# A recommendation tower's opening: diagonal copies and casts moved to ScalarE, later lookup additions, identity products ahead

## The edit

TensorE gets 37 products with the identity at its start, into banks that are written again later. ScalarE takes the casts of the splits of the small tables' rows and of the top weights, placed between its copies of the sums, while VectorE keeps the subtractions. ScalarE also takes the diagonal copies of tiles 0 and 1. The second early lookup stands after sum 15 instead of 17. In every tile the first addition of lookup parts moves from ahead of the diagonal copies to behind the first pair products. ScalarE's `own_weights` are spread between its bank copies.

```diff
+        WARM_FULL = 9
-        LOOK_EARLY = (14, 17)
+        LOOK_EARLY = (14, 15)
         IDS_FIRST = 8
+        SMALL_CASTS, TOP_CASTS = (5, 8, 14), (18, 20, 22)
...
-            sp.wait_ge(top_split, 2 * SPLITS - 1)
+            sp.wait_ge(top_cast, SPLITS)
...
-            def split_small():
-
-                dve.wait_ge(small_rows_loaded, 16)
+            def split_small(n):
+
                 left = small_rows[0:SMALL_PARTS].rearrange("p (x k) -> p x k", k=EMB)
...
+                dve.wait_ge(small_cast, n + 1)
+                nc.vector.tensor_tensor(left, left, small_parts[:, :, n, :], ALU.subtract).then_inc(small_split, 1)
...
+            def split_top(b):
+
+                dve.wait_ge(top_cast, b + 1)
+                nc.vector.tensor_tensor(top1_dense, top1_dense, top_parts[:, b, :],
+                                        ALU.subtract).then_inc(top_split, 1)
...
-                if look and not late_look:
-                    add_parts(i, q, 1, (q + 1) % 2, 0)
                 for h in range(2):
...
-                    for g in range(G):
+                    for g in range(0 if early else G):
                         lanes = slice(EMB * g, EMB * (g + 1))
                         nc.vector.tensor_copy(diag[half % 2][lanes, :, 0:FIELDS, g], x[lanes]).then_inc(half_ready, 1)
...
+                    if look and not late_look and h == 0:
+                        add_parts(i, q, 1, (q + 1) % 2, 0)
...
             find_rows(0, 0, 0, 0, first_onehots)
-            split_small()
-            find_rows(0, 1, 0, 1, second_onehots)
-            split_top()
+            split_small(0)
+            await_ids(0, 1, 0)
+            for a in range(PER8):
+                find_eight(0, 1, 0, 1, a, second_onehots)
+            split_small(1)
+            for a in range(PER10):
+                find_ten(0, 1, 0, 1, a, second_onehots)
+            split_top(0)
+            split_top(1)
...
-            product_tile(0, 0, look=False, find=False)
+            product_tile(0, 0, look=False, find=False, early=True)
...
-            product_tile(0, 1, late_look=True)
+            product_tile(0, 1, late_look=True, early=True)
...
-                pe.wait_ge(small_split, 2 * SPLITS - 1)
+                pe.wait_ge(small_cast, SPLITS)
...
+            def warm_up():
+
+                banks = acc_first + acc_second
+                for n in range(WARM_FULL):
+                    nc.tensor.matmul(banks[n % 4][:, 0:P], identity[:, :], identity[:, :], start=True, stop=True)
+                for parts in (2, 4, 1):
+                    wid = P // parts
+                    for x in range(BANK_STEPS):
+                        for c in range(parts):
+                            nc.tensor.matmul(banks[x % 4][wid * c:wid * (c + 1), 0:FIELDS1 * G],
+                                             identity[:, wid * c:wid * (c + 1)], identity[:, 0:FIELDS1 * G],
+                                             start=True, stop=True)
+
+            warm_up()
             pe.wait_ge(pair_w_ready, 4)
...
+                    if early:
+
+                        pe.wait_ge(diag_early, G * (half + 1))
...
+            def cast_small(n):
+
+                if n == 0:
+                    act.wait_ge(small_rows_loaded, 16)
+                else:
+                    act.wait_ge(small_split, n)
+                nc.scalar.copy(small_parts[:, :, n, :],
+                               small_rows[0:SMALL_PARTS].rearrange("p (x k) -> p x k", k=EMB)).then_inc(small_cast, 1)
+
+            def cast_top(b):
+
+                if b == 0:
+                    act.wait_ge(small_loaded, 16 * SMALL_LOADS)
+                else:
+                    act.wait_ge(top_split, b)
+                nc.scalar.copy(top_parts[:, b, :], top1_dense).then_inc(top_cast, 1)
+
+            def early_diag(q, h):
+
+                act.wait_ge(raw_ready, q + 1)
+                wait_for(act, triples_done, 2 * BANKS_PER_HALF * (2 * q + h - 1))
+                for g in range(G):
+                    lanes = slice(EMB * g, EMB * (g + 1))
+                    nc.scalar.copy(diag[h][lanes, :, 0:FIELDS, g],
+                                   raw[lanes, HALF * h:HALF * (h + 1), :]).then_inc(diag_early, 1)
...
             for j in range(FIELDS):
                 if j == IDS_FIRST:
                     convert_ids(0, 1, 0)
+                if j in SMALL_CASTS:
+                    cast_small(SMALL_CASTS.index(j))
+                if j in TOP_CASTS:
+                    cast_top(TOP_CASTS.index(j))
...
             dense_by_feature()
+            act.wait_ge(diag_ones, 2 * G)
+            for h in range(2):
+                early_diag(0, h)
             convert_ids(0, 2, 0)
             await_sums()
-            for d in range(NB_):
-                own_weights(d)
+            own_weights(0)
             act.wait_ge(dense_w_loaded, 16 * STACK)
             for n in range(BANKS_PER_TILE):
+                own_weights(n + 1)
                 copy_triples(0, n)
             convert_ids(0, 3, 0)
             first_weights_by_feature()
+            early_diag(1, 0)
             second_weights_by_feature()
...
             for r in range(FIRST_RESULTS):
                 copy_result(0, 0, r)
+            early_diag(1, 1)
             for n in range(BANKS_PER_TILE):
```

More of the change, by code:

```diff
@@ L208, in build @@
         diag_ones = sem("diag_ones")
+        diag_early = sem("diag_early")
+        small_cast = sem("small_cast")
+        top_cast = sem("top_cast")
         w2_loaded = [sem(f"w2_loaded{i}") for i in range(len(W2_PARTS) - 1)]
@@ L604, in add_parts, with product_tile @@
                     mybir.AxisListType.X, ALU.add).then_inc(look_added, 1)
-            def product_tile(i, q, look=True, find=True, late_look=False):
+            def product_tile(i, q, look=True, find=True, late_look=False, early=False):
                 dve.wait_ge(gathered[q], i * (16 * LARGE) + 16 * LARGE)
@@ L628, in product_tile @@
                     wait_for(dve, triples_done, i * (2 * BANKS_PER_BLOCK) + 2 * BANKS_PER_HALF * (half - 1))
-                    for g in range(G):
+                    for g in range(0 if early else G):
                         lanes = slice(EMB * g, EMB * (g + 1))
                         nc.vector.tensor_copy(diag[half % 2][lanes, :, 0:FIELDS, g], x[lanes]).then_inc(half_ready, 1)
-                    nc.vector.tensor_copy(dst[:, :, FIRST + CROSS:COLS], x[:, :, A0:C0]).then_inc(half_ready, 1)
+                    nc.vector.tensor_copy(dst[:, :, FIRST + CROSS:COLS], x[:, :, A0:C0]).then_inc(
+                        half_ready, 1 + G * early)
                     for d in range(NB_):
@@ L771, in dense_by_feature, with triple_banks @@
                     ins.then_inc(ring_filled, 1)
-            def triple_banks(i, n):
+            def triple_banks(i, n, early=False):
                 half, s = divmod(n, BANKS_PER_HALF)
@@ L897, in first_tile @@
                 for n in range(BANKS_PER_TILE):
-                    triple_banks(0, n)
+                    triple_banks(0, n, True)
                 first_weights_by_feature()
@@ L913, in second_tile @@
                 for n in range(BANKS_PER_TILE):
-                    triple_banks(0, BANKS_PER_TILE + n)
+                    triple_banks(0, BANKS_PER_TILE + n, True)
                     if n == LOOK8_AFTER:
```

## The program it belongs to

```
def _cin_layer(x_prev, x0, W, b):
    return jnp.einsum('bik,bjk,hij->bhk', x_prev, x0, W) + b[None, :, None]
e = jnp.stack([tbl_0[ids[:, 0]], ..., tbl_25[ids[:, 25]]], axis=1)   # 2048 x 26 x 32
x1 = _cin_layer(e, e, W1, b1)                                        # 128 outputs
x2 = _cin_layer(x1, e, W2, b2)                                       # 128 outputs
z = jnp.sum(jnp.concatenate([x1, x2], axis=1), axis=-1)
h = jnp.concatenate([z, dense_ctx], axis=1)                          # 256 + 16
h = jnp.maximum(h @ W_top1 + b_top1, 0.0)                            # 512
h = jnp.maximum(h @ W_top2 + b_top2, 0.0)                            # 256
y = h @ W_top3
```

## Where the time went without the edit

| | |
|---|---|
| median of 3 runs | 499.07 us (498.67 to 499.08) |
| profiled execution | 499.86 us, span 497.7 us |
| busy share | TensorE 94%, VectorE 75%, GpSimd 67%, ScalarE 40% |
| chain that ended last | TensorE 87%, VectorE 9% |
| first and last start of a transpose on VectorE | 36.4 and 435.6 us |
| VectorE before transposes, idle for gathered rows | 19.3 us in 7 tiles |
| one product `sums` in the chain after the first four | 0.76 us |
| eight one-hot compares of the second tile | 2.53 us, from 21.02 us |
| early lookups start on TensorE | 23.92 and 28.40 us |

### Profiler output for the unedited kernel

One profiled execution on the slowest core, in us unless ns is written; L12 is line 12 of the kernel. 1 busy time (PEld: TensorE's weight loads), 2 busy tenths in 40 slices (PEclk: granted clock), 3 DMA queues, 4 the chain that ended last, 5 costly groups with the idle time before them and its releaser, 6 DMA issues.

```text
span 497.7 us, 12855 instructions
## 1 busy us (share of the span) xinstructions
PE 467.3 (94%) x4720; PEld 445.7 (90%) x4720; DVE 374.9 (75%) x1323; ACT 199.3 (40%) x521; POOL 332.5 (67%) x328
## 2 busy tenths in 40 slices
PE   2994888889999999999999999999999999999997
PEld 1553887879999999999999999999999999999995
DVE  5989999689969797886959595968869595849000
ACT  7648523404334252424242433425242424243432
POOL 6878877777777777777777777777777777500000
PEclk9997989999999999999999999999999999999999
DMA  7511020012121202011121111120201112100000
GB/s 262 197 22 44 13 59 15 13 25 51 23 52 18 56 14 58 13 41 32 25 47 23 49 22 50 18 54 12 60 13 31 41 25 47 22 6 12 7 8 0
DMA packets 22043, 19.64 MB, mean 39 GB/s; under 512 B 7080, under 2 KB 18800, under 8 KB 22016
## 3 DMA queue, kind: packets, MB, share of 16 engines
q1 hardware_dynamic: 11776, 14.04, 8.9%
q0 software_dynamic: 10240, 5.26, 7.3%
HBM read 16.23 MB, written 0.01 MB: 33 GB/s over the span
## 4 chain that ended last, share of the span: by engine, by line
PE 87%; DVE 9%; DMA 1%; issue 1%; ACT 1%; SPq 0%; DVEq 0%; ACTq 0%
PE acc_first L783 22%; PE acc_z L809 18%; PE acc_second L792 15%; PE acc_look L708 6%; PE acc_mlp L869 6%; PE acc_z L818 4%; PE acc_mlp L860 4%; PE acc_mlp L861 3%; DVE late L463 3%; PE acc_mlp L875 2%; PE acc_mlp L734 1%; DMA weights<-in_L_rec_W 1%; DVE pairs L634 1%; DVE diag L631 1%; DVE pairs L650 1%; PE acc_z L837 1%
## 5 line engine op out<-in xcount | busy, mean ns | idle before, releaser
L401 POOL DMA_INDIRECT rows<-in_tbl,ids_all x320 | 331.6, 1036 | 99.3 <-issue 97.2
L783 PE MATMUL acc_first<-diag,pairs 128*127 128x108 f32 x1024 | 139.1, 279 | 9.6 <-DVE pairs L650 9.6
L783 PEld LDWEIGHTS acc_first<-diag,pairs 128*127 128x127 f32 x1024 | 124.7, 193 | 13.9 <-DVE pairs L650 8.0
L792 PE MATMUL acc_second<-diag,pairs 128*89 128x92 f32 x1024 | 102.6, 244 | 0.0
L809 PE MATMUL acc_z<-trip,weights 127*128 127x128 f32 x832 | 98.0, 276 | 1.2 <-ACT weights L975 0.8
L1016 ACT COPY trip<-acc_first 127x432 f32<-127x432 f32 x128 | 66.4, 519 | 80.7 <-PE acc_first L783 78.4
L809 PEld LDWEIGHTS acc_z<-trip,weights 127*128 127x128 f32 x832 | 95.3, 192 | 1.5 <-ACT weights L975 1.0
L792 PEld LDWEIGHTS acc_second<-diag,pairs 128*89 128x89 f32 x1024 | 93.7, 159 | 0.0
L631 DVE COPY diag<-raw 32x416 f32<-32x416 f32 x128 | 71.2, 557 | 26.8 <-PE acc_second L792 23.5
L634 DVE TENSOR_TENSOR pairs<-raw 128x288 f32<-128x288 f32 (+8 forms) x288 | 71.3, 321 | 0.0
L650 DVE TENSOR_TENSOR pairs<-raw 128x288 f32<-128x288 f32 x128 | 56.0, 449 | 0.0
(11 more groups left out here) (101 smaller groups left out, 421.4 us busy)
## 6 DMA issues: line engine op xcount, KB each, us to landing
ids_int<-in_ids_small SPq DMA_DIRECT2D x17, 384.0 KB, 3.6
rows<-in_tbl,ids_all POOLq DMA_INDIRECT x320
gram<-trip SPq DMA_DIRECT2D x112, 8.5 KB
trip<-trip SPq DMA_DIRECT2D x90, 18.0 KB
weights<-in_L_rec_W SPq DMA_DIRECT2D x2, 512.0 KB, 10.1
top<-in_W_top SPq DMA_DIRECT2D x2, 512.0 KB, 10.3
pairs<-in_rows_small SPq DMA_DIRECT2D x1, 800.0 KB, 8.3
trip<-trip SPq DMA_DIRECT2D x32, 8.5 KB
```

The lines of the kernel that those rows point to most:

```text
L401: nc.gpsimd.indirect_dma_start(out=rows[t % 2][:, EMB * f:EMB * (f + 1)], out_offset=None, in_=tables[f], in_offset=bass.IndirectOffsetOnA ...
L783: ins = nc.tensor.matmul(acc_first[n % 2][0:FIRST, FIELDS1 * G * x:FIELDS1 * G * (x + 1)], pairs[half % 2][:, t, 0:FIRST], diag[half % 2][ ...
L792: ins = nc.tensor.matmul(acc_second[n % 2][0:SECOND, SECOND_FIELDS * G * x:SECOND_FIELDS * G * (x + 1)], pairs[half % 2][:, t, FIRST:COLS] ...
```

## Expected

TensorE was taken to bound the kernel after the opening: 6.9 us lost against 4.5 regained, 2.4 later, about 0.5 more at ScalarE, tile 2 near 112.8 instead of 111.84; about +1 us, 500.1 us, range 496.3 to 502.3.

## On the chip

Run time went up by 5.5%.

The changed kernel takes 526.56 us (524.58 to 528.17, 4 runs), against 499.03 us for the kernel before (4 runs beside it): a ratio of 1.0551, 95% interval 1.0512 to 1.0591. It is 5.5% slower, far outside the range of the prediction. The profiled execution took 527.34 us, its span is 525.6 us (497.7 before).

What follows compares the result with a forecast made beforehand.

Steps and rivals of the forecast that it cites:

- TensorE sets the end after the opening: After the opening: TensorE's last wait for VectorE ends at 111.84 us; tile 2's start, predicted near 112.8, decides the time.
- the later addition removes a wait ahead of tile 2: Before tile 2: adding lookup parts later removes VectorE's wait, and VectorE's work is then behind TensorE; no size given.
- The loss through the casts: Opening, ScalarE: casts wait behind ids and sums; early lookups start near 26.5 us, not 23.9; 6.9 us lost.
- The diagonal copies: Tiles 0 and 1: VectorE freed of 4.5 us a tile; ScalarE waits about 0.5 us more before the second weights' copies.
- The wide weights: Opening, tile 0: these weights come 2.4 us later, as 6.9 us is lost and 4.5 got back.
- The warm-up: TensorE's start: it quickens the first sums, but ids and casts hold the path; no size given.
- list of TensorE's waits for VectorE: After the opening: TensorE's only waits for VectorE there end at 45.7, 94.2 and 111.84 us.

## Review

### Why the prediction was wrong

**The main cause was outside what it looked at.** The prediction held that TensorE sets the end after the opening, and so asked only when tile 2 starts; it came to +1 us. That step failed: moving the first addition of lookup parts, in every tile of the loop, was priced only as the wait that it takes away once, and its cost in the loop was put at nothing. The addition empties the bank `acc_look`, which TensorE's lookup in the 1250-row table writes next, after bank 5 (of banks 0 to 7) of the same tile. Put behind the diagonal copies, which themselves wait for TensorE's bank 3, the addition is done about 1.25 us after TensorE wants to go on: twelve waits, 17.0 us, and 2.9 us more from the half clock after the first. With this move alone the kernel took 518.56 us, against 499.26; with all of the change but the move, 509.45 us instead of 526.56; and with the move and that lookup after bank 7 instead of 5, but nothing else of the change, 496.73 us. The chain is a loop: TensorE's bank releases the copies, these hold up the addition, and that holds up TensorE.

**That the later addition removes a wait ahead of tile 2 was right.** Before, VectorE waited 4.97 us for a lookup ahead of the addition in tile 2 (it began at 101.50 us), and TensorE then waited 1.94 us for VectorE ahead of tile 2's banks; with the move alone tile 2 started 1.25 us sooner. It was worth 1.25 us once, against 21 us.

**The loss through the casts was right.** The prediction said that the casts stand behind ids that arrive near 19.7 us and behind sums, that the early lookups then start near 26.5 us, and that VectorE loses 6.9 us. The ids' conversion ran at 19.14 us, the casts took 1.52 us (1.6 assumed), and the lookups started at 27.19 us. VectorE sat idle for 9.07 us until the first cast of the top weights, and its transpose of tile 0 started 7.6 us later. With only the casts, VectorE's new order in the opening and the earlier second lookup, the kernel took 506.40 us, 7.1 us more.

**The diagonal copies were mis-sized.** The prediction put what ScalarE adds ahead of the second weights at 0.5 us, a wait for tile 1's transposed rows, and left out how long the four diagonal copies behind that wait take. They took 3.86 us, 0.94 us each, where VectorE needs 0.56 us each, and the second weights' copies started at 80.55 us instead of 75.06. TensorE idled 4.15 us and its granted clock was 0.50 from 83 to 86 us. Tile 1 began 7.1 us late instead of the about 3 that the wide weights' lateness would give. The wide weights themselves were 3.1 us late, against 2.4 foretold. Tile 2 started 6.0 us late instead of 1. With the diagonal copies (and the spread `own_weights` copies) alone the kernel was 0.6% slower in its quickest six of ten runs and 1.3% by the median of all; in the profiled one, VectorE's gain of 4.7 us after tile 0 turned into a wait of 5.03 us for tile 1's gathered rows, which came late for a reason that no run shows. So what the diagonal copies cost apart from that is read from the trace of the full change only.

The Trainium skill gives a formula for an ACTIVATE with immediate scale and bias in "ScalarE: Activation LUTs", section "What ACT_TABLE_LOAD costs": 186 ns and 0.833 ns for each element of a lane. An estimate by it for a contiguous copy of 452 elements is 0.56 us, and the trace agrees with 0.54. For the 416 elements of a diagonal copy the estimate is 0.53 us, and the trace has 0.94, which decides. These writes go to every fourth float. The Trainium skill, "SBUF — State Buffer", section "Door 1: The DMA port swizzle", names a penalty when an access crosses into a new line of 16 bytes; whether that is the reason was not tested.

**The warm-up quickened the first sums and was worth almost nothing, as foretold.** With the identity products ahead, the first sum took 1.00 us instead of 1.85. But ScalarE's copy of the ninth sum stood behind the ids and a cast, and TensorE then waited 3.41 us for a bank. With the casts but without the identity products tile 0 was transposed at 44.13 us, with them at 44.03.

The parts do not add up to the whole: 7.1 us for the casts, 3 for the diagonal copies (6.5 by the median of all ten runs) and 19.3 for the move make 29.4 or more, and 27.5 were measured. That they share waits is likely and not shown.

The prediction's list of TensorE's waits for VectorE left one out, of 2.89 us, ending at 62.79 us, for the wide weights. It counted these weights' lateness all the same, so this changed nothing.

### What to carry to other kernels

Before an instruction is moved in a loop's body, list what its end releases, not only what it waits for: a cheap instruction that empties a bank may be the one that the busiest engine needs next. Moving it behind a wait on that same engine closes a circle, and then the distance in TensorE's program between the release and the use has to cover all that stands between; moving the use by two banks was worth 21.8 us here (518.56 to 496.73).
Work handed to an idle engine is done in that engine's order: what stands ahead of it there (ids in flight, sums not yet filled), and what stands behind it, decide the price.

### What the runs showed of the hardware

- The same diagonal copy, 32 partitions by 416 floats written to every fourth float, took 0.94 us on ScalarE and 0.56 us on VectorE, while ScalarE's contiguous copy of 452 floats took 0.54 us.
- A wait of TensorE of 2.73 us was followed by a granted clock of 0.51 for 6 us (134 to 140 us). With the addition moved alone a wait of 3.33 us was followed by 0.50 only from 130 to 132 us, and by 1.00 again from 134 us. After the eleven shorter waits, of 1.21 to 1.67 us, the clock stayed at 1.00.
- "TensorE: Matmul & The Clock Gate" of the Trainium skill, section "What's actually happening", states two levels, 1.2 GHz after idleness and 2.4 GHz after work, and the trace agrees.
- The start of the last gather of tile 1 moved between kernels whose opening is the same: 64.87 us in the kernel before, 60.04 with the addition moved alone, and 59.76 with the addition and the lookup moved. The cause is open.
- A shift of tile 2's start came through to the end unchanged: from it to the end of the span were 385.9 us in the kernel before, in the full change with the addition put back, and with only the addition and the lookup moved, though tile 2 started at 111.84, 119.34 and 110.52 us.
